# A new order for all stages of a transformer block with eight experts, and clears behind more of GpSimd's result scatters

**Profile.** One profiled execution on the slowest core, in us unless ns is written; L12 is line 12 of the kernel. 1 busy time (PEld: TensorE's weight loads), 2 busy tenths in 40 slices (PEclk: granted clock), 3 DMA queues, 4 the chain that ended last, 5 costly groups with the idle time before them and its releaser, 6 DMA issues.

```text
span 201.5 us, 6240 instructions
## 1 busy us (share of the span) xinstructions
PE 170.6 (85%) x2034; PEld 133.8 (66%) x2034; DVE 135.4 (67%) x462; ACT 132.1 (66%) x329; POOL 113.4 (56%) x137
## 2 busy tenths in 40 slices
PE   7987989989999979999778697699899799989600
PEld 2644566657856767888637685686798798979400
DVE  2674795599989988896826678963444355545484
ACT  5459559864795986857980689665577477767400
POOL 8313040022010209999988947899999977765610
PEclk9999999999999999999855899999999999999985
DMA  5999999600000001114227456658577884898637
GB/s 161 329 339 394 419 422 422 266 10 3 3 0 3 5 0 43 31 43 112 79 76 203 143 148 185 159 148 239 170 210 208 243 240 148 236 253 258 186 94 218
DMA packets 25887, 34.50 MB, mean 171 GB/s; under 512 B 3687, under 2 KB 17911, under 8 KB 24577
## 3 DMA queue, kind: packets, MB, share of 16 engines
q1 hardware_dynamic: 22848, 28.96, 46.2%
q0 software_dynamic: 2272, 4.24, 6.0%
q10 hardware_dynamic: 736, 0.93, 1.3%
HBM read 20.23 MB, written 14.33 MB: 172 GB/s over the span
## 4 chain that ended last, share of the span: by engine, by line
PE 38%; issue 16%; DVE 12%; POOL 12%; DMA 11%; ACT 8%; SPq 1%; POOLq 1%; DVEq 0%; ACTq 0%
POOL rows_y L1392 7%; DMA tab<-tables 4%; PE ps L752 4%; PE ps L771 4%; PE ps L754 3%; PE ps L629 3%; POOL wmod_sb L1352 3%; PE ps L681 3%; DMA rows_y<-khat,tab 3%; DMA tab<-rows_x 2%; PE ps L655 2%; PE ps L735 2%; PE ps L568 2%; PE ps L573 2%; PE ps L667 2%
## 5 line engine op out<-in xcount | busy, mean ns | idle before, releaser
L1392 POOL DMA_INDIRECT rows_y<-khat,tab x39 | 38.1, 978 | 15.0 <-issue 8.4
L1385 POOL DMA_INDIRECT rows_x<-hrow,slot x32 | 32.1, 1004 | 12.2 <-issue 12.2
L1327 ACT ACTIVATE h1b<-ps,w_all 128x128 f32<-128x128 f32 x78 | 24.2, 363 | 13.0 <-PE ps L754 12.5
L752 PE MATMUL ps<-xt,w_all 128*128 128x128 f32 x156 | 26.9, 296 | 3.8 <-DVE xt L1124 1.9
L1131 DVE SCALAR_TENSOR_TENSOR hu<-ps,w_all,h1b 128x128 f32<-128x128 f32 x78 | 23.4, 344 | 9.9 <-ACT h1b L1327 8.7
L771 PE MATMUL ps<-w2f,hs 128*128 x156 | 25.8, 288 | 4.5 <-ACT hs L1334 2.4
L1352 POOL MEMSET wmod_sb<- 128x512 f32 x49 | 26.7, 545 | 0.0
L1124 DVE TENSOR_SCALAR xt<-ps 128x128 f32<-128x128 f32 x39 | 11.2, 289 | 21.9 <-PE ps L741 20.1
L752 PEld LDWEIGHTS ps<-xt,w_all 128*128 128x128 f32 x156 | 21.3, 198 | 6.5 <-DVE xt L1124 4.0
L771 PEld LDWEIGHTS ps<-w2f,hs 128*128 128x128 f32 x156 | 20.4, 191 | 7.2 <-issue 6.4
L754 PE MATMUL ps<-xt,w_all 128*128 128x128 f32 x156 | 24.5, 281 | 0.0
(11 more groups left out here) (202 smaller groups left out, 347.8 us busy)
## 6 DMA issues: line engine op xcount, KB each, us to landing
w_all<-w SPq DMA_DIRECT2D x39, 258.0 KB
rows_x<-hrow SPq DMA_DIRECT2D x1, 8320.0 KB, 28.1
tab<-rows_x SPq DMA_DIRECT2D x39, 65.0 KB, 3.3
qexp<-rows_y SPq DMA_DIRECT2D x3, 512.0 KB, 6.9
xs<-x SPq DMA_DIRECT2D x4, 256.0 KB, 8.0
tab<-tables SPq DMA_DIRECT2D x1, 1024.0 KB, 8.3
w_all<-w_t SPq DMA_DIRECT2D x1, 1024.0 KB, 7.5
out<-vpad SPq DMA_DIRECT2D x3, 256.0 KB, 3.6
```

The costliest lines, as they stand in the source:

```text
L752: nc.tensor.matmul(tile(bank_h1(j), k), wbuf[:, j % NW, k * P:(k + 1) * P], xt[:, j % 2], start=True, stop=True)
L1327: nc.scalar.activation(h1b[:, j % 2, k], tile(bank_h1(j), k), ACT.Identity, bias=wbuf[:, j % NW, 2 * HID + k:2 * HID + k + 1]).then_inc(h1 ...
L1385: nc.gpsimd.indirect_dma_start(rows_x, bass.IndirectOffsetOnAxis(slot[:, b, c, r:r + 1], axis=0), hrow[:, b, c, r, :], None, bounds_check= ...
L1392: nc.gpsimd.indirect_dma_start(rows_y, bass.IndirectOffsetOnAxis(xbuf[:, j % NX, D + 1:D + 2].bitcast(U32), axis=0), yrow[:, j % NY, :], None,
```

**Timings so far.**

- median of 3 runs: 207.29 us (199.62 to 209.26)
- the profiled execution's own time: 203.47 us
- its span in the profile: 201.5 us
- mean granted TensorE clock in it: 0.949
- PE busy: 170.6 us (85%)
- DVE busy: 135.4 us (67%)
- ACT busy: 132.1 us (66%)
- POOL busy: 113.4 us (56%)
- share of the chain that ended last: PE 38%, issue 16%, DVE 12%, POOL 12%, DMA 11%, ACT 8%

**Task.**

```python
h = _layernorm(x) * (1 + ca) + sa
x = x + ga * attn(h)            # 16 heads of 8, rotary q and k, decaying causal retention,
                                # group norm, gate silu(h @ Wg.T), output Wo
h = _layernorm(x) * (1 + cb) + sb
x = x + gb * ffn(h)

# ffn: 8 experts, the top 2 of each token
gating = softmax(X @ Wg + bg)
top_k_indices = argsort(gating)[..., -2:]
h1 = einsum('bsd,edh->bseh', X, W1) + b1
h3 = einsum('bsd,edh->bseh', X, W3) + b3
h = silu(h1 * h3)                                   # hidden width 256
expert_outputs = einsum('bseh,eho->bseo', h, W2) + b2
mixed = sum(topk_w[..., None] * topk_out, axis=2)
return mixed @ Wf + bf
```

**Modification.** Every stage gets new slots in `AT`, and the shared PSUM banks are dealt out anew. No stage is added or dropped, and each does what it did. In addition GpSimd's clear follows the result scatters of blocks 0 to 32, no longer only those of blocks 0 to 16. The table's core, with the other rows left out:

```diff
-    "PG": (155, 301, 350, 953),
+    "PG": (85, 222, 542, 881),
-    "A": (176, 203, 253, 293, 342, 376, 421, 450, 514, 557, 591, 637, 731, 780, 826, 878),
+    "A": (176, 231, 266, 293, 321, 366, 417, 447, 487, 528, 611, 676, 731, 786, 831, 865),
-    "HR": (657, 805, 904, 1165),
+    "HR": (601, 696, 934, 1172),
-    "DST": (682, 815, 946, 1161),
+    "DST": (620, 767, 958, 1174),
-    "SC": (698, 715, 732, 749, 766, 783, 800, 817, 834, 851, 867, 884, 901, 918, 935, 952, 969, 986, 1003, 1020, 1036, 1053, 1070, 1087, 1177, 1194,
-        1211, 1245, 1279, 1296, 1312, 1329),
+    "SC": (634, 651, 668, 685, 714, 731, 748, 765, 782, 798, 815, 832, 849, 866, 883, 900, 970, 987, 1004, 1020, 1037, 1054, 1088, 1105, 1189, 1206,
+        1223, 1240, 1274, 1291, 1308, 1325),
-    "BC": (1104, 1121, 1138, 1157, 1228, 1262, 1346, 1363, 1380, 1397, 1414, 1431, 1448, 1465, 1481, 1498, 1515, 1532, 1544, 1556, 1568, 1580, 1592,
-        1604, 1616, 1628, 1640, 1652, 1664, 1676, 1688, 1700, 1718, 1734, 1749, 1766, 1781, 1793, 1806),
+    "BC": (1071, 1122, 1139, 1156, 1172, 1257, 1341, 1358, 1375, 1392, 1409, 1426, 1443, 1460, 1477, 1494, 1510, 1527, 1544, 1561, 1578, 1595, 1612,
+        1629, 1646, 1663, 1679, 1696, 1713, 1730, 1747, 1764, 1781, 1798, 1810, 1822, 1834, 1846, 1858),
...
-                    if j < FIRST[2]:
+                    if j < NBLK - 6:
                         pause(IDLE_Y)
```

More of the change, by code:

```diff
@@ L95 @@
 AT = {
-    "ST1": (38, 103, 160, 270),
-    "SD1": (51, 116, 197, 385),
-    "RS1": (55, 120, 247, 406),
+    "ST1": (38, 103, 168, 315),
+    "SD1": (51, 118, 197, 365),
+    "RS1": (55, 126, 202, 408),
     "MODA": (57,),
     "XND": (60,),
-    "XN1": (60, 125, 252, 463),
+    "XN1": (60, 131, 206, 412),
     "MODCA": (64,),
-    "HT": (70, 144, 273, 509),
+    "HT": (70, 163, 312, 560),
     "WVC": (72,),
     "MOD": (75,),
-    "HM": (77, 174, 315, 516),
-    "PQ0": (85, 184, 332, 531),
+    "HM": (77, 174, 319, 573),
@@ L124 @@
-    "VE1": (151, 322, 573, 794),
-    "PG": (155, 301, 350, 953),
-    "KADD": (155, 249, 459, 634),
[10 rows of a table removed]
[L137 to L168, removed]
-    "HR": (657, 805, 904, 1165),
-    "PRB": (676, 786, 940, 1155),
-    "PFX": (678, 803, 942, 1157),
-    "DST": (682, 815, 946, 1161),
-    "WGT": (691, 798, 955, 1170),
-    "SC": (698, 715, 732, 749, 766, 783, 800, 817, 834, 851, 867, 884, 901, 918, 935, 952, 969, 986, 1003, 1020, 1036, 1053, 1070, 1087, 1177, 1194,
-        1211, 1245, 1279, 1296, 1312, 1329),
@@ L176 @@
[L176 to L185, removed]
[32 rows of a table removed]
+    "PQ0": (95, 184, 340, 585),
+    "GATE": (98, 237, 568, 910),
+    "PQ1": (104, 193, 374, 599),
+    "MT": (114,),
+    "RQ0": (114, 195, 352, 597),
+    "RQ1": (120, 205, 389, 614),
+    "MTE": (120,),
+    "PK0": (122, 203, 384, 623),
@@ new lines @@
+    "QADD": (128, 213, 397, 622),
+    "PK1": (132, 212, 399, 651),
+    "RK0": (134, 214, 410, 638),
+    "VN": (141, 274, 520, 751),
+    "RK1": (143, 227, 423, 663),
+    "QX0": (146, 253, 431, 656),
+    "PV": (149, 247, 455, 641),
+    "KADD": (151, 235, 431, 702),
+    "VNE": (152, 326, 546, 761),
[17 rows of a table added]
+    "MTL": (306,),
+    "OSQ": (342, 493, 733, 944),
+    "VAR": (357, 500, 740, 951),
+    "GSD": (368, 512, 758, 967),
+    "OSB": (370, 519, 777, 983),
+    "GRS": (372, 516, 762, 971),
+    "GBC": (379, 525, 769, 978),
@@ new lines @@
+    "WOG": (383,),
+    "RST": (393, 536, 776, 985),
+    "Z1": (401, 555, 789, 998),
+    "Z3": (416, 566, 797, 1006),
+    "WO": (426, 575, 810, 1015),
+    "X2": (441, 590, 829, 1032),
+    "HOME": (444,),
+    "ST2": (450, 603, 837, 1040),
+    "SD2": (463, 626, 850, 1058),
+    "RS2": (473, 635, 854, 1062),
+    "XN2": (478, 640, 859, 1068),
+    "H2T": (496, 661, 877, 1086),
+    "H2E": (502, 672, 888, 1104),
+    "LOG": (511, 689, 897, 1113),
+    "LG": (522, 709, 913, 1129),
+    "TOP": (531, 717, 922, 1137),
@@ new lines @@
+    "EXP": (545, 730, 933, 1149),
+    "PRB": (561, 741, 946, 1161),
+    "W2F0": (565,),
+    "W2E0": (584,),
+    "WGT": (585, 753, 953, 1169),
+    "HB": (595, 685, 917, 1161),
+    "HR": (601, 696, 934, 1172),
+    "PFX": (609, 749, 948, 1165),
+    "DST": (620, 767, 958, 1174),
+    "SC": (634, 651, 668, 685, 714, 731, 748, 765, 782, 798, 815, 832, 849, 866, 883, 900, 970, 987, 1004, 1020, 1037, 1054, 1088, 1105, 1189, 1206,
+        1223, 1240, 1274, 1291, 1308, 1325),
+    "BM": (669,),
@@ L218 @@
+    "GT": (698, 850, 1140, 1406),
+    "W2F1": (722,),
+    "GWE": (731, 875, 1152, 1470),
+    "W2E1": (738,),
+    "B2": (762, 960, 1186, 1849),
+    "X2F": (783, 985, 1254, 1885),
+    "W2F2": (820,),
+    "W2E2": (837,),
+    "W2F3": (852,),
+    "LST": (863, 1072, 1202),
[30 rows of a table added]
 }
@@ L220 @@
     "MODA": (0,),
-    "HT": (1, 1, 2, 0),
+    "HT": (1, 0, 1, 2),
     "MOD": (2,),
[L223 to L242, removed]
-    "W2F0": (0,),
-    "W2F1": (2,),
+    "PG": (0, 2, 1, 2),
+    "PQ0": (1, 0, 1, 2),
+    "PQ1": (2, 2, 1, 1),
+    "MT": (0,),
+    "PK0": (1, 1, 0, 1),
+    "PK1": (2, 0, 1, 1),
+    "VN": (0, 2, 2, 1),
+    "PV": (1, 0, 0, 0),
+    "B2F": (2,),
+    "KT": (2, 0, 0, 0),
+    "SM": (1, 2, 2, 2),
+    "VAR": (0, 2, 2, 0),
+    "RST": (2, 0, 1, 2),
+    "WO": (2, 1, 0, 1),
+    "H2T": (1, 2, 1, 2),
+    "LOG": (1, 2, 0, 2),
+    "W2F0": (0,),
+    "HB": (0, 1, 1, 0),
+    "PFX": (2, 0, 2, 1),
+    "GT": (0, 2, 1, 2),
+    "W2F1": (1,),
+    "B2": (2, 1, 1, 1),
     "W2F2": (1,),
     "W2F3": (0,),
-    "BX": (0, 2, 1, 0, 2, 0, 1, 0, 2, 1, 0, 2, 1, 0, 1, 0, 1, 0, 2, 0, 2, 0, 2, 0, 2, 0, 2, 0, 2, 0, 2, 0, 2, 0, 2, 0, 2, 0, 2),
+    "BX": (2, 0, 0, 2, 0, 1, 0, 2, 0, 2, 0, 2, 1, 0, 2, 1, 0, 1, 0, 1, 0, 1, 2, 0, 1, 2, 0, 1, 2, 0, 1, 2, 0, 1, 2, 0, 1, 2, 0),
 }
```

**After the run.** The kernel now needs 4.0% more time.

The kernel after took 209.54 us (median of 10 runs, 206.90 to 211.43), the kernel before 204.44 us over its 10 runs (199.62 to 209.26). The ratio is 1.040 (95% interval 1.028 to 1.051). It compares undisturbed runs only; that is why it lies above the ratio of the two medians, 1.025. The profiled execution after took 208.77 us, with a span of 206.8 us.

A forecast was written before the change was run, and what follows sets the result against it. GpSimd's stretch of scatters and clears was taken to set the end. Order -5.5 us and clears +3.8 us gave about -1.7 us of span; with the median before (207.3 us) judged slow, 204 us was predicted, range 198.5 to 209.5 us.

The forecast's parts named there:

- the sum: Change of span: -5.5 us from the earlier result 6 and +3.8 us from the added clears, about -1.7 us.
- I take 5 to 6 us less for result 6: GpSimd's queue up to result 6: an earlier first scatter and empty slots bring result 6 forward by 5 to 6 us.
- some 60 slots that the new table leaves empty: GpSimd's table before result 6: some 60 empty slots where it had none, against result 6 starting 8.7 us late.
- 16 x 0.24 = 3.8 us: GpSimd, results 17 to 32: each added clear makes a scatter cost 1.67 us in place of 1.43, +3.8 us.
- the forecast of the other side: TensorE limits up to the first scatter, GpSimd lags, row loads stall TensorE: about 212 us; slower by over 2%: 0.22.

**Why the prediction was wrong.**

**The outcome.** A small gain was forecast (204 us, -1.6%), and the kernel became slower: 209.54 us beside 204.44 us, ratio 1.040. The time is just above the range, which ended at 209.5 us. Of the 3.3 us of forecast gain the sum gave 1.7; the rest was taken off because the median of three runs before, 207.29 us, looked too slow, and over ten runs it was indeed 204.44 us. The main cause is the new order, not the added clears: with the order alone and the old clears the kernel took 208.19 us where the kernel before took 203.16 us on the same chip, a ratio of 1.031. The largest part of this that an experiment gave back hangs on TensorE's clock in the first 45 us. With six spare matmuls in the gap where TensorE waits for the modulation weights, and nothing else changed, the new order took 204.83 us beside 203.15 us, a ratio of 1.016; 3.36 us of 208.19 us came back. The intervals of the two ratios overlap (1.019 to 1.042, 0.999 to 1.033), but the mean granted clock was 0.938 to 0.963 in all six runs with the spare matmuls and 0.920 to 0.932 in all four without, and the traces bear it out, with the clock at 1.00 in place of 0.66 from 10 to 15 us, 0.95 from 20 to 40 us and 0.97 from 40 to 60 us, and the first token scatter 2.39 us earlier.

**The step that failed.** It was "I take 5 to 6 us less for result 6", read off the slots: the first token scatter moves by 64 slots, so 6.3 us. The table itself moves result 6 by only 5 slots (1346 to 1341). The rest was to come from GpSimd, which ran 8.7 us behind its slots there and was to catch up in some 60 slots that the new table leaves empty. It did not: at 0.1 us a slot it was 10.7 us behind at the first token scatter and still 10.5 us at result 6, which came 1.28 us later and not 5 to 6 us earlier. The traces show three things in its place.

- The start. The first score step kept its slot (176) and began at 22.46 us in place of 18.89. The modulation weights came at 9.15 us in place of 8.04. TensorE was idle 1.29 us for VectorE's normed rows, `xn`, worked 0.63 us, and was idle 1.28 us for the weights; near 8.1 us its clock went from 1.00 to 0.50, and the first large products took about twice their time (2.05 us for two matmuls, 1.10 before). In one execution of the new order, with two more row buffers and the old clears, the weights were there at 8.04 us and the clock held: the first score step began at 19.20 us, 0.31 us behind the old order. A slot of the table says nothing about the clock. The Trainium skill says in "TensorE: Matmul & The Clock Gate", section "HAM oscillation — how this bites in real kernels", that waits for data let the array fall back to its slow clock, so that the next stretch of work starts slow. The traces agree in kind, though the waits in that section's example are about 3 to 5 us long and those here 1.2 to 1.3 us: the order alone fell to 0.50 at about 10.5 us behind a wait of 1.24 us, and where spare matmuls filled this wait the clock was 1.00 throughout. That section's own cure is a loop order in which the array does not wait between its stretches of work.
- What was won in the attention part was real: from the first score step to the first token scatter 51.60 us, before 56.21.
- It was given back behind the first token scatter. GpSimd needs 70.50 us from there to result 6, before 68.18; it was 70.50 to 72.61 us in all seven profiles of the new order and 67.37 to 68.18 us in all three of the old one. This loss does not hang on the clock at the start: with the spare matmuls the first token scatter came 4.26 us earlier than before (70.84 us), and result 6 only 0.64 us earlier (142.64 us). What follows is read from the traces; no run tried it. The addition for the keys (1.29 us) now stands among the token scatters; at 106.10 us GpSimd waits 3.48 us for the slots of batch 2, which VectorE writes at 105.04 us, before 99.80. So when result 0 is due, 22 token scatters are done and not 24, and each of the two that are left costs 1.67 us ahead of result 6. The scatters of batches 0 and 1 had moved forward, those of batch 2 had not (slot 970, was 969); the empty slots between them, which were counted as room to catch up, became GpSimd's wait for batch 2.

**The clears.** Their price, 16 x 0.24 = 3.8 us, was right where it was worked out, on the old order: with the clears added to it alone, the stretch from result 6 to the last result grew by 3.77 us in the trace (48.16 to 51.93). It was wrong to add it to the new order in full. There the results come late enough that GpSimd, once it has caught up, waits for them anyway (50.68 us from result 6 without the clears); with the clears it takes 52.10 us, 1.42 us more, and 1.35 us by the medians, which isn't clear of the noise. So the prediction had 2.4 us too much here, which made its miss smaller.

**What the forecast of the other side had.** It named waits for row loads behind GpSimd's scatters as the way to a slower kernel, with 212 us. These waits did grow (TensorE's own, from 140 to 192 us: 1.3 us before, 3.6 us after). But two more row buffers shortened the stretch from result 6 by 2.97 us in the new order (50.68 to 47.71) and by 2.34 us in the old one (48.16 to 45.82): the wait belongs to both. With the clears in place, more buffers won nothing that can be told (210.57 us).

**Not the cause.** The gate product of batch 0 stands ahead of the first q product in the new order. With it put back behind the q and k products the kernel was slower still (212.00 us), and the clock fell all the same. Nor was it the place of the row transposes: put behind the output products, they cost more (211.23 us).

**What stays open.** Filled gap and 14 row buffers were not tried together, nor was the filler on the kernel before, whose own runs vary from 199.6 to 209.4 us; so the share of the clock in the difference rests on one experiment and is not known to better than about 1%. The filler was tried where TensorE had waited 0.25 us for `xn`, not where it had waited 1.29 us, as in the profile of the kernel after; there the clock had fallen 0.2 us into the wait that the filler would fill. Why the weights land later in the new order was not found: its second request starts at 1.80 us in all seven profiles of the new order, and at 1.68 us in all three of the old one, but in one of the seven they were there at 8.04 us all the same. Of the 5.22 us at the last result, 1.09 us are the clears' and 2.97 us came back with the filler; what makes up the last 1.16 us no run separates. The six more table loads on ScalarE were not isolated.

**What to carry to other kernels.**

A table of slots is a forecast of its own: before you count a moved slot as time, look at the first mark that did not move. If that one comes late in the trace, what stands behind it starts late too, and an engine that waits for data early on can lose its clock as well; a few spare matmuls in such a gap are cheap to try. Empty slots are room to catch up only if the data for the next slot is there by then. When two limits lie close together, price a cost on the order in which it will run: the same 16 clears were worth 3.77 us on one order and 1.42 us on the other. And moving the first of a chain of scatters forward wins only if what feeds the later ones moves too.

**What the runs showed of the hardware.**

- GpSimd's scatter with a clear of 512 columns behind it repeats every 1.67 us (0.97 + 0.55 + a gap of 0.16), without it every 1.27 us: a clear of 0.55 us costs about 0.40 us, because the gap ahead of a scatter is 0.30 us without the clear and 0.16 us with it. The prediction's 0.24 us was the mean of a tail that partly waited for results; that its product was right for the old order is for that reason partly luck.
- The clock fell in every profile in which TensorE began the second modulation product at 8.89 us or later without a filler, and held in three where it began at 7.71 to 8.04 us. In one of the old order it fell at about 7.5 us, ahead of that product (8.32 us). The length of one idle stretch does not tell: the clock held behind an idle 1.52 us with 0.17 us more before the product, and fell behind an idle 1.59 us. By the windows the falls lie at about 7.5, 8.1, 8.4, 8.8, 10.0 and 10.5 us in the six profiles.
- A second dip of the clock, between 34 and 44 us, stands in six of the seven profiles of the new order, and in none of the three of the old one. In all seven TensorE paused for 1.3 to 2.7 us inside one run of small score matmuls at 31 to 39 us; in the old order no such pause was longer than 0.5 us. What it is, the profile does not show ("issue"). The second does not need the first: one profile had no first dip and the second all the same, after a pause of 1.34 us. With the gap at 8 us filled there was a pause of 1.91 us and no dip; why it held there is open.
